# A two-layer graph network on one core: stores of the second dense stage's rows issued by SyncE behind its loads instead of by ScalarE

### Which function is being tuned?

```python
x = layernorm(x + L0(x, edge_attr, src, dst, ...))     # attention over edges, gate beta
# second layer: what the kernel calls d2 (dense rows), b2 (edge rows) and c (rows with edges)
X0 = x @ w1
X1 = x @ w2
msgs = X1[src] * edge_weight[:, None]
agg = segment_sum(msgs, dst, num_segments=N)
x = layernorm(x + relu(X0 + agg + b))
```

### Which lines change?

SyncE issues the stores of d2, and ScalarE no longer does. Within b1, from step 13 on, every second step of SyncE's program ends with one store. After b1, SyncE alternates: the load of group g, then the store of group g-15. The loads of stage c's `xg` tiles follow in SyncE's program after the last store. The store waits for both parts of the normalising; the last group's store also waits, as before, until all others have landed.

```diff
@@ SyncE
+            def store_z(g):
+                sp.wait_ge(S["out_d2"], g + 1)
+                sp.wait_ge(S["na_d2"], g + 1)
+                store_group(sp, out, "z_st", g, g % U)
+
...
                 if s % 2 == 1 and U <= g < G1:
                     load_h(g)
-            for g in range(G1, G):
-                load_h(g)
+                if s % 2 == 1 and s // 2 >= 6:
+                    store_z(s // 2 - 6)
+            for g in range(G1, G + UV + 3):
+                if g < G:
+                    load_h(g)
+                if g - UV - 3 > (T2 + 4) // 2 - 7:
+                    store_z(g - UV - 3)
...
@@ ScalarE
-            def d2_store(g):
-                act.wait_ge(S["na_d2"], g + 1)
-                store_group(act, out, "z_st", g, g % U)
-
...
                     if g >= 4:
                         d2_rows(g - 4)
-                    if g >= 5:
-                        d2_store(g - 5)
...
-            for g in range(G1, G + 5):
+            for g in range(G1, G + 4):
                 if g < G:
                     d2_evict(g)
-                if g - 4 < G:
-                    d2_rows(g - 4)
-                d2_store(g - 5)
+                d2_rows(g - 4)
                 if g - 2 < G:
                     d2_spread(g - 2)
```

### What did one profiled run look like?

The page is one execution under the profiler, slowest core; times in us unless marked ns, Lnnn a source line. Parts: engine busy times, 40 slices in busy tenths (PEclk is TensorE's granted clock), DMA queues, the critical chain, the costliest instruction groups (busy, mean ns, idle before and its releaser), DMA issues.

```text
span 1607.0 us, 34395 instructions
## 1 busy us (share of the span) xinstructions
PE 1208.6 (75%) x9183; PEld 1080.9 (67%) x9183; DVE 1308.8 (81%) x4874; ACT 1214.0 (76%) x4223; POOL 1035.0 (64%) x1182
## 2 busy tenths in 40 slices
PE   0799999999999994019888887888888868677770
PEld 0788888888888883018777776766666657666660
DVE  1688888888888887989999998899999997666662
ACT  0599999999999996008999998999999993222220
POOL 0766666666666660006666667788888884777776
PEclk9999999999999997559999999999999999988885
DMA  4799999999999996904555555999999962333321
GB/s 148 245 330 327 325 326 326 318 329 325 326 327 326 326 326 234 289 24 137 180 179 179 179 179 176 307 290 292 292 292 289 292 232 85 93 96 96 94 88 37
DMA packets 210146, 371.98 MB, mean 231 GB/s; under 512 B 36740, under 2 KB 67821, under 8 KB 208935
## 3 DMA queue, kind: packets, MB, share of 16 engines
q1 hardware_dynamic: 120822, 200.48, 40.4%
q10 hardware_dynamic: 57771, 108.12, 18.1%
q0 software_dynamic: 31360, 61.17, 12.3%
HBM read 231.39 MB, written 161.37 MB: 244 GB/s over the span
## 4 chain that ended last, share of the span: by engine, by line
ACT 37%; DVE 31%; issue 13%; POOL 12%; DMA 4%; PE 2%; DVEq 1%; SPq 1%; ACTq 0%; POOLq 0%
ACT hout L721 12%; POOL out_z L512 11%; ACT scan_buf L721 11%; DVE stats L966 6%; DVE hpre L1147 5%; ACT big L740 5%; DVE scan_buf L1111 4%; ACT lv L753 2%; ACT em L681 2%; DVE val L1062 2%; DVE big L1137 2%; ACT scan_buf L800 2%; DVE o L1094 2%; DVE val L1083 1%; DMA val<-val 1%
## 5 line engine op out<-in xcount | busy, mean ns | idle before, releaser
L966 DVE BATCH_NORM_STATS2 stats<-hpre 128x6 f32<-128x256 f32 x882 | 334.8, 420 | 1.8
L464 POOL DMA_INDIRECT ring_a<-in_x,gidx x196 | 185.2, 945 | 174.7 <-PE pt L554 135.2
L721 ACT ACTIVATE hout<-hpre,nb,rs 128x128 f32<-128x128 f32 x686 | 292.3, 480 | 2.1 <-DVE hout L976 1.6
L721 ACT ACTIVATE scan_buf<-hpre,nb,rs 128x128 f32<-128x128 f32 x686 | 291.8, 480 | 2.4 <-DVE scan_buf L976 2.1
L1005 DVE SCALAR_TENSOR_TENSOR hpre<-pd,beta,xg 128x128 f32<-128x128 f32 x784 | 220.7, 344 | 28.0
L563 PE MATMUL pd<-w_sx,scan_buf 128*128 128x129 f32 x1568 | 230.7, 276 | 0.0
L467 POOL DMA_INDIRECT ring_b<-in_x,gidx x196 | 185.3, 945 | 60.5 <-issue 60.5
L497 POOL DMA_INDIRECT big<-h_tab,gidx x196 | 193.4, 987 | 35.9 <-POOL big L503 29.9
L616 PEld LDWEIGHTS pk<-w_sb,scan_buf 128*128 128x128 f32 x1568 | 208.6, 193 | 6.9
L563 PEld LDWEIGHTS pd<-w_sx,scan_buf 128*128 128x128 f32 x1568 | 208.0, 192 | 2.8
L616 PE MATMUL pk<-w_sb,scan_buf 128*128 128x128 f32 x1568 | 207.6, 276 | 0.0
(11 more groups left out here) (194 smaller groups left out, 3396.2 us busy)
## 6 DMA issues: line engine op xcount, KB each, us to landing
xg<-in_x SPq DMA_DIRECT2D x196, 256.0 KB
scan_buf<-in_xT SPq DMA_DIRECT2D x196, 256.0 KB
val<-h_tab SPq DMA_DIRECT2D x139, 256.0 KB, 4.6
h_tab<-hout ACTq DMA_DIRECT2D x98, 256.0 KB
h_tab<-scan_buf ACTq DMA_DIRECT2D x98, 256.0 KB
out_z<-hout ACTq DMA_DIRECT2D x98, 256.0 KB
out_z<-scan_buf ACTq DMA_DIRECT2D x98, 256.0 KB
h_two<-h_tab SPq DMA_DIRECT2D x57, 256.0 KB, 9.0
```

Source lines behind the costliest of these rows:

```text
L464: gp.indirect_dma_start(out=ring_a[:, u, :], out_offset=None, in_=x[:, :], in_offset=bass.IndirectOffsetOnAxis(ap=gidx[:, k, 0:1], axis=0))\
L721: ins = act.activation(hout[ju][:, i * D:(i + 1) * D], hpre[:, ju, i * D:(i + 1) * D], ACT.Identity, bias=nb_of(ju, i), scale=rs_of(ju, i))
L966: ins = dve.bn_stats(stats[:, ju, i, :, :].rearrange("p j s -> p (j s)"), two)
```

### What were the times without the change?

| what | value |
|---|---|
| median of 3 runs | 1596.84 us |
| profiled execution: time, span | 1608.62 us, 1607.0 us |
| ScalarE (ACT) busy | 1214.0 us, 76% |
| VectorE (DVE) busy | 1308.8 us, 81% |
| GpSimd (POOL) busy | 1035.0 us, 64% |
| TensorE (PE) busy | 1208.6 us, 75% |
| chain that ended last, by engine | ACT 37%, DVE 31%, issue 13%, POOL 12%, DMA 4% |
| stores of `out_z` issued by ScalarE | 196, of 256 KB |

### What happened to the run time?

Run time stayed within half a per cent, up by 0.46%.

The changed kernel takes 1605.74 us (median of 30 runs, 1600.39 to 1616.55), the kernel before 1597.95 us in runs beside it (30 runs, 1593.63 to 1608.98). The ratio is 1.0046, with a 95% interval of 1.0028 to 1.0064: about 7 us slower.

What follows compares the result with a forecast made beforehand. Beside stage b2 the kernel was taken to be bound by ScalarE and VectorE together. The terms -1 + 2.5 + 5 gave +6.5 us, so 1603.4 us, range 1591 to 1621.

Steps and rivals of the forecast that it cites:

- a fourth that was put at nothing: Beside stage b2: loads and stores sharing one queue fit beside the gathers within a group's 2.16 us; counted as 0.
- its way to a faster kernel: b1 and d2: 196 stores freed from ScalarE issue stalls give back 10 to 20 us, about 1589 us; faster by over 0.3%: 0.2.
- ScalarE gains 1 us from the issues it no longer makes: Stage b2 and b1 together: DMA issues hide behind ScalarE's work, so 0 to 2 us gained, 1 in the sum.
- the queue shared by loads and stores costs nothing: Beside stage b2: 0.96 us a load and 0.68 us a store fit into a group's 2.16 us; counted as 0.
- The rival, that one queue falls behind: Loads and stores on one queue: it might stretch every group, towards 1620 us; no separate chance given.
- the store of group 45, behind four loads that wait for the scatter, costs 2.5 us: End of b1: store lands at 1015 us or later, VectorE waits about 4.5 us, 2.22 already there; 2.5 us lost.
- the tile loads behind the last store cost 5 us: End of d2: `xg` loads follow the last store, landing takes up to 4.6 us, TensorE's transposes come after; about 5 us lost.

### Why was the prediction right?

The main cause of the slowdown is the order in which SyncE issues, at two places. With the stores of groups 45 and 46 issued ahead of SyncE's wait for the scatter, and the first tile loads of stage c ahead of the last stores, all stores still on SyncE, the kernel took 1.0003 times the time before (0.9994 to 1.0013); the change itself took 1.0046 (1.0028 to 1.0064). Each place costs by itself, put alone into the kernel before: the two late stores 1.0033 (1.0020 to 1.0046), the late tile loads 1.0025 (1.0000 to 1.0050, so this one by its time only just; in the traces TensorE waits 11.87 us for the tile, as it does with the change).

The forecast was 1603.4 us, 6.5 us over the time before, made of three terms and of a fourth that was put at nothing. Measured was a median of 1605.74 us, about 7 us more than before. Two of its figures are rounded up: 4.5 us less the 2.22 that were there already is 2.3 and not 2.5, and 1596.84 plus 6.5 is 1603.3. For its way to a faster kernel it freed each store by 0.05 to 0.1 us; no run shows such a stall.

- **That ScalarE gains 1 us from the issues it no longer makes** didn't show over the whole kernel. ScalarE's program can issue a store while its engine is still executing: in the timeline before, a store's issue of 0.34 us stood at 1152.39 us inside an activation from 1152.09 to 1152.67 us. The Trainium skill's page "DMA: Bandwidth & Descriptors", section "Issuing engines are not separate DMA queues", says that issuing from several engines saves only the time that the sequencer takes to initiate a DMA. That agrees here: from 1060 to 1290 us the two queues took 45.1% and 32.3% of the DMA engines, the one queue 75.1%. One store was not hidden: before the change ScalarE's first copy of stage c waited 1.45 us until it could issue the last store. With all stores on SyncE and the first tile loads ahead of them the first product of stage c started 1.6 us sooner, but the last ten groups of d2 took 23.4 us instead of 22.2, and the time was 1.0003.
- **That the queue shared by loads and stores costs nothing** held: with all stores on it and the order mended, 1.0003. The rival, that one queue falls behind and stretches every group by enough to reach 1620 us, would have shown in that run; a cost of about 1 us, made good elsewhere, would not.
- **That the store of group 45, behind four loads that wait for the scatter, costs 2.5 us** named the right place and undersized it. The trace has VectorE waiting 4.86 us for that store, against 4.5 us forecast, and the stretch from the end of b1 to the end of d2 went from 324.52 to 327.02 us. That this is just the 2.5 is luck: 1.8 us were lost around the stall, and the rest elsewhere, by amounts that one trace can't tell from chance. Over eight executions of the kernels tried, the stretch around the stall is 3.1 us longer where the stores are late, and with only the two late stores the kernel took 0.33%, 5.3 us, more. The store's order accounted for a wait; how long it lasts differs between executions (4.86, 5.56 and 6.26 us).
- **That the tile loads behind the last store cost 5 us** named the right place and oversized it. The first copy of stage c did come 5.2 us later (6.62 us after VectorE's copy of the last sum, with which stage b2 ends, against 1.42 us before the change). What reached VectorE's copy of the carry, without which stage c can't add its rows, was 2.7 us in that pair of traces, counted from the copy of the last sum; counted from group 185 on, over all eight traces, late tile loads cost 2.9 us, and put alone into the kernel before they cost 0.25%, 4.0 us (0 to 8). The forecast took for the landing the 4.6 us of a load under full traffic; the first tile took 2.77 us (1315.61 to 1318.38), when the DMA engines, at 0.93 beside stage b2, had been down to 0.41 from 1302 to 1313 us. And part of the delay was given back by TensorE's clock, which the forecast hadn't looked at, as the last section shows.

So the places and the direction were foreseen for the right reason: two kinds of DMA that had been early became late, and little could be gained from issues that were hidden. That the sum came within 1 us of the measured 7 is partly luck: by the traces the late store cost 0.6 us more than forecast, the late tile loads 2.1 us less, and the gain of 1 us didn't show.

What stays open: the two traces differ by 4.35 us without the start, the times by 7 us, also between executions that are taken to have the same wait at the start (7.0 and 6.8). One trace is one execution, and the stretch from the end of b1 to the end of d2 alone varied by 2.4 us in two executions of one kernel. How long a late store's stall lasts, and whether the shared queue costs 1 us in the middle of d2, stays open too.

### What carries over to other kernels?

An engine that issues DMAs in order is a queue of waits before it is a queue of transfers. When a transfer is moved to another issuer, list what that issuer waits for ahead of it (here a scatter: SyncE stood for 6.3 us, from 990.63 to 996.93 us, in the trace of the changed kernel) and what now stands behind it (here loads that had been 30 us early). If the old issuer's issue was hidden behind work in the trace, there is little to win. Here whether the queue is shared mattered less than the order: the loss of 0.46% went with six DMA issues put back in place (1.0003 left, 0.9994 to 1.0013).

### What did the runs show of the hardware that wasn't expected?

**TensorE's clock gave back part of a delay.** Windows of the kernel before, while stage c starts (columns: window, length, PE, PEld, DVE, ACT, POOL, granted clock, DMA share, GB/s):

```profile
1321.00:1327.00 6.00, 0.00 (x0) 0.00 (x0) 3.44 (x13) 4.52 (x13) 1.20 (x3) 0.60 0.46 175
1327.00:1332.50 5.50, 5.43 (x25) 5.34 (x26) 0.00 (x0) 1.00 (x3) 0.00 (x0) 0.50 0.03 8
1332.50:1338.00 5.50, 3.90 (x32) 3.41 (x31) 2.35 (x9) 1.09 (x2) 0.00 (x0) 1.00 0.00 0
```

The same of the changed kernel:

```profile
1313.00:1318.30 5.30, 0.00 (x0) 0.00 (x0) 0.78 (x4) 0.74 (x2) 0.00 (x0) 0.50 0.57 181
1318.30:1321.40 3.10, 3.02 (x15) 3.02 (x16) 0.00 (x0) 1.01 (x2) 0.00 (x0) 0.51 0.63 201
1321.40:1326.50 5.10, 5.10 (x47) 5.03 (x46) 0.00 (x0) 2.24 (x5) 0.00 (x0) 1.00 0.01 3
```

After its idle time TensorE works at 1.2 GHz (a granted clock of 0.50), then at 2.4 GHz. Before the change that lasted 5.5 us of its work and covered the whole first product of stage c (1327.07 to 1331.1 us, pairs of instructions of 0.63 us); with the change it lasted 3.1 us and covered only transposes, and the product ran at full clock in pairs of 0.39 us. From the start of that product to the transpose of the sums it took 7.46 us before and 4.87 us after, which is 2.6 of the 5.3 us by which the product began later. When the clock rises also differs between executions: in the kernel before with only the two stores late, whose stage c starts in the same order, the granted clock was 0.50 up to 1324.8 us and 1.00 after it, so it rose within the first product (1321.93 to 1325.5 us), and the same stretch took 6.26 us instead of 7.46.

**One small DMA at the start took 3 or 17 us.** The wait of VectorE for it was 17.31, 16.86, 17.30, 16.56 and 16.98 us in five of the traces and 3.33, 3.47 and 3.15 us in three. It is in none of the code that was changed, and the difference is larger than the effect of any change measured here. The times of a kernel fall into two clusters accordingly, with medians 11 us apart (1604.2 and 1615.2, 1597.2 and 1608.4), and their share differs from run to run, which widens the intervals of the ratios and moves a ratio by itself. Why the DMA takes one time or the other was not tried.
